# Normalisation moved from VectorE to ScalarE, token halves made straight from PSUM, and a new merged order of all stages

### What does this kernel compute?

```python
def _layernorm(x, axis=-1, eps=1e-05):
    m = jnp.mean(x, axis=axis, keepdims=True)
    v = jnp.var(x, axis=axis, keepdims=True)
    return (x - m) / jnp.sqrt(v + eps)

x = x + _L0_gnn_ref(_layernorm(x), adj, ...)   # attention over the graph
x = x + _L0_ffn_ref(_layernorm(x), ...)        # 8 experts, 512 hidden, top 2
x = x + _L1_gnn_ref(_layernorm(x), adj, ...)   # two convolutions, four LSTMs
x = x + _L1_ffn_ref(_layernorm(x), ...)        # 8 experts, 128 hidden, top 2
x = x + _L2_gnn_ref(_layernorm(x), ..., adj, ...)   # attention over edges
x = x + _L2_ffn_ref(_layernorm(x), ...)        # 16 experts, 256 hidden, top 2
x = x + _L3_gnn_ref(_layernorm(x), ..., adj, ...)   # three-hop convolution
x = x + _L3_ffn_ref(_layernorm(x), ...)        # 8 experts, 256 hidden, top 2
```

```python
for e in range(E):
    h = act(x @ W1[e] + b1[e])
    out = out + combine[..., e:e + 1] * (h @ W2[e] + b2[e])
```

### Which lines change?

A norm's normalised tokens are made by ScalarE as `rstd * x + shift`, with `shift = -mean * rstd` for each token. ScalarE negates the mean and GpSimd multiplies it by the reciprocal deviation. In the routing, ScalarE reads the turned tokens from PSUM twice (high half and fp32 copy), and VectorE makes the low half from PSUM in place of GpSimd. The costs that `merged` uses, `YIELD` (with a new term for each kind of stage) and `DELAY` are other numbers, so that all instructions stand in another order. The arithmetic of the matmuls is as it was.

```diff
 class Norm(Stage):
-    COSTS = ("V.8", "V.3", "G1.1", "V.3 v.7")
+    COSTS = ("V.8", "V.3", "G1.8 a.1", "A.3 a.6")
...
+    def act(self, act, t):
+        chip, side = self.chip, self.side
+        if t == 2:
+            act.wait_ge(self.stats_step, self.n * 2 + 2)
+            act.activation(side.minus_mean[:, :], side.means[:, :, 0], ACT.Copy, scale=-1.0).then_inc(self.negated, 1)
         if t == 3:
-            dve.wait_ge(self.rstd_step, self.n * 2 + 2)
+            act.wait_ge(self.rstd_step, self.n * 3 + 3)
             for b in range(GB):
-                dve.tensor_scalar(tile_of(side.xn, b), chip.graph(self.g, b), side.means[:, b, 0:1],
-                                  side.rstd[:, b:b + 1], ALU.subtract, ALU.mult)\
-                    .then_inc(self.xn_ready, 1)
+                act.activation(tile_of(side.xn, b), chip.graph(self.g, b), ACT.Identity,
+                               bias=side.shift[:, b:b + 1], scale=side.rstd[:, b:b + 1]).then_inc(self.xn_ready, 1)
...
             pool.tensor_tensor(side.rstd[:, :], side.var_eps[:, :], chip.const("minus_half"), ALU.pow)\
+                .then_inc(self.rstd_step, 1)
+            pool.wait_ge(self.rstd_step, self.n * 3 + 2)
+            pool.wait_ge(self.negated, self.n + 1)
+            pool.tensor_tensor(side.shift[:, :], side.minus_mean[:, :], side.rstd[:, :], ALU.mult)\
                 .then_inc(self.rstd_step, 1)
...
 class Routing(Stage):
-    TOKENS, EXPONENTIALS = 3, 6
-    COSTS = ("P.4", "V.6", "a.5 P.5", "g1.2 V.1", "V.3", "V.2", "A.1 V.8", "V1.6", "V1.4", "P.4", "A.5")
+    TOKENS, EXPONENTIALS = 2, 6
+    COSTS = ("P.4", "A1.1", "V.6 P.9", "V.1", "V.3", "V.2", "A.3 V1.1", "V1.1", "V.8", "P.2", "A.6")
...
     def act(self, act, t):
-        if t == 2:
-            self.turned.wait_taken(act)
-            act.activation(chip.tokens_high[g][:, :], self.xt[:, :], ACT.Copy).then_inc(self.high_ready, 1)
+        if t == 1:
+            self.turned.wait_filled(act)
+            act.activation(chip.tokens_high[g][:, :], self.turned.psum[:, :], ACT.Copy).then_inc(self.high_ready, 1)
+            act.activation(self.xt[:, :], self.turned.psum[:, :], ACT.Copy).then_inc(self.xt_ready, 1)
...
-    def pool(self, pool, t):
-        chip, g = self.chip, self.norm.g
-        if t == 3:
-            pool.wait_ge(self.high_ready, self.n + 1)
-            pool.tensor_tensor(chip.tokens_low[g][:, :], self.xt[:, :], chip.tokens_high[g][:, :].bitcast(F32),
-                               ALU.subtract).then_inc(self.low_ready, 1)
     def dve(self, dve, t):
-        if t == 1:
-            self.turned.wait_filled(dve)
-            dve.tensor_copy(self.xt[:, :], self.turned.psum[:, :]).then_inc(self.turned.taken, 1)
+        if t == 2:
+            dve.wait_ge(self.xt_ready, self.n + 1)
+            dve.tensor_tensor(chip.tokens_low[g][:, :], self.turned.psum[:, :], chip.tokens_high[g][:, :].bitcast(F32),
+                              ALU.subtract).then_inc(self.turned.taken, 1)
...
-YIELD = {"chains": [[0.25, 0.75], [-0.25, 0.0], [0.0, -0.75], [-0.5, -0.75]],
-         "mixtures": [[0.75, 0.0], [-0.5, -0.25], [-0.5, -0.5], [-0.25, -0.5]],
-         "tables": 1.0, "biases": 1.25, "splits": [1.25, 1.5, 1.5, 0.75]}
-DELAY = {"layer_one": 1.0, "tables": 8, "split2": 12.0, "split3": 56.0, "second": 8.0}
+YIELD = {"chains": [[0.25, 0.6], [0.0, 0.0], [0.0, 0.0], [-0.5, -0.75]],
+         "mixtures": [[0.0, 0.0], [-0.5, -0.5], [0.0, -0.25], [-0.1, 0.0]],
+         "tables": 0.8, "biases": 1.25, "splits": [1.5, 0.5, 2.35, 2.6], "stages": {"Up": 0.0, "Down": 0.5, "Spread": 0.0, "Hid": 0.0, "Scale": 0.0, "High": 0.0, "Low": 0.0, "Norm": 0.0, "Routing": 0.0, "Attention": -0.1, "Lstm": 0.0, "Edges": 0.0, "Hops": 0.15, "Convolutions": 0.0, "Tail": 0.25, "AddHidden": 0.15}}
+DELAY = {"layer_one": 17.0, "tables": 0, "split2": 33.0, "split3": 63.0, "second": 20.0}
...
-                if best is None or start + row.yields < best[0]:
-                    best = start + row.yields, ready, row
+                rank = start + row.yields + YIELD["stages"].get(type(stage).__name__, 0.0)
+                if best is None or rank < best[0]:
+                    best = rank, start, ready, row
```

More of the change, by code:

```diff
@@ L188, in __init__ @@
         self.rstd = self.sb("rstd", [P, GB])
+        self.minus_mean = self.sb("minus_mean", [P, GB])
+        self.shift = self.sb("shift", [P, GB])
         self.total = self.sb("total", [P, GB])
@@ L456, in __init__ @@
         self.rstd_step = side.sem("rstd_step")
+        self.negated = side.sem("mean_negated")
         self.xn_ready = side.sem("xn_ready")
@@ L488, in pool @@
                 .then_inc(self.rstd_step, 1)
-            pool.wait_ge(self.rstd_step, self.n * 2 + 1)
+            pool.wait_ge(self.rstd_step, self.n * 3 + 1)
             pool.tensor_tensor(side.rstd[:, :], side.var_eps[:, :], chip.const("minus_half"), ALU.pow)\
+                .then_inc(self.rstd_step, 1)
+            pool.wait_ge(self.rstd_step, self.n * 3 + 2)
+            pool.wait_ge(self.negated, self.n + 1)
+            pool.tensor_tensor(side.shift[:, :], side.minus_mean[:, :], side.rstd[:, :], ALU.mult)\
                 .then_inc(self.rstd_step, 1)
@@ L514 @@
     ticks = 15
-    COSTS = ("P.8", "g1.2 A.5", "P.8", "A.6", "P1.3", "A.5 V.6", "V.4", "V.6", "V.6", "A1.5", "P.8", "A.5 V.1",
-             "P1.7", "V1.1", "")
+    COSTS = ("P.4", "g1.3 A.5", "P.9", "A.6", "P1.3", "A.5 V.6", "V.4", "V.6", "V.6", "A1.5", "P.4", "A.5 V.1",
+             "P.9", "V1.1", "")
     def __init__(self, side, norm):
@@ L629, in __init__ @@
         self.turned, self.gated, self.turned_weights = b0.fill(), b1.fill(), b2.fill()
-        self.high_ready, self.low_ready = side.sem("tokens_high_ready"), side.sem("tokens_low_ready")
+        self.high_ready = side.sem("tokens_high_ready")
         self.top_step, self.exp_ready = side.sem("top_step"), side.sem("exp_ready")
@@ L635, in __init__ @@
         self.steps = 0
-        self.xt = side.work[0]
+        self.xt, self.xt_ready = side.work[0], side.sem("tokens_ready")
         self.A_END = 1 + self.full
@@ L640, in __init__ @@
         self.before = count_of(side, "route_steps", self.STEPS)
-        self.done = [self.turned_weights.done, (self.low_ready, self.n + 1)]
+        self.done = [self.turned_weights.done, self.turned.done]
     def wait_tokens(self, pe):
         pe.wait_ge(self.high_ready, self.n + 1)
-        pe.wait_ge(self.low_ready, self.n + 1)
+        self.turned.wait_taken(pe)
     def wait_weights(self, pe):
@@ L654, in pe @@
         if t == 2:
-            self.turned.wait_taken(pe)
+            pe.wait_ge(self.xt_ready, self.n + 1)
             self.gated.wait_free(pe)
@@ L684, in act @@
                            ACT.Copy).then_inc(self.turned_weights.taken, 1)
-    def pool(self, pool, t):
-        chip, g = self.chip, self.norm.g
-        if t == 3:
-            pool.wait_ge(self.high_ready, self.n + 1)
-            pool.tensor_tensor(chip.tokens_low[g][:, :], self.xt[:, :], chip.tokens_high[g][:, :].bitcast(F32),
-                               ALU.subtract).then_inc(self.low_ready, 1)
     def dve(self, dve, t):
-        chip, E, n = self.chip, self.layer.E, self.n
+        chip, g, E = self.chip, self.norm.g, self.layer.E
         logits = self.side.logits[:, :, 0:E]
-        if t == 1:
-            self.turned.wait_filled(dve)
-            dve.tensor_copy(self.xt[:, :], self.turned.psum[:, :]).then_inc(self.turned.taken, 1)
+        if t == 2:
+            dve.wait_ge(self.xt_ready, self.n + 1)
+            dve.tensor_tensor(chip.tokens_low[g][:, :], self.turned.psum[:, :], chip.tokens_high[g][:, :].bitcast(F32),
+                              ALU.subtract).then_inc(self.turned.taken, 1)
         if t == 3:
@@ L911, in costs @@
     def costs(self, k):
-        return [("A", 0.5)]
+        return [("A", 0.6)]
     def needs(self, k):
@@ L970, in costs @@
     def costs(self, k):
-        return [("G", 1.2) if self.mix.is_pooled(self.mix.units + k) else ("V", 0.6)]
+        return [("G", 1.25) if self.mix.is_pooled(self.mix.units + k) else ("V", 0.6)]
     def needs(self, k):
@@ L1032 @@
     chained = True
-    COSTS = ("A.5", "P.4", "V.8", "V.3", "G1.1", "V1.1", "V.6", "V.6", "V.6")
+    COSTS = ("A.5", "P.4", "V.8", "V.3", "G1.4", "V1.3", "V.6", "V.6", "V.6")
     def __init__(self, mixture):
@@ L1289, in costs @@
         if t == 0:
-            return [("P", 2.8)] if p == 1 else [("P", 2.0), ("A", 1.1)]
+            return [("P", 2.8)] if p == 1 else [("P", 2.0), ("A", 0.9 + 0.35 * p)]
         if part == 0:
@@ L1295, in costs @@
         if part == 2:
-            inputs = [("p", 1.8)] if t < self.UNIT and p > 1 else []
+            inputs = [("p", 1.4 + 0.2 * (p - 2))] if t < self.UNIT and p > 1 else []
             return [("V", 0.1 + 0.5 / p if t < self.UNIT else 0.3 + 1.8 / p)] + inputs
@@ L1397 @@
     ticks = 3
-    COSTS = ("V.6", "P.7", "V.6")
+    COSTS = ("V.6", "P.4", "V.6")
```

(13 more changed lines are left out.)

### What does the profiler show before the change?

The page is one execution under the profiler, slowest core; times in us unless marked ns, Lnnn a source line. Parts: engine busy times, 40 slices in busy tenths (PEclk is TensorE's granted clock), DMA queues, the critical chain, the costliest instruction groups (busy, mean ns, idle before and its releaser), DMA issues.

```text
span 553.1 us, 8671 instructions; the slowest of 8 cores (546.5 to 553.1 us)
## 1 busy us (share of the span) xinstructions
PE 460.3 (83%) x2049; PEld 338.5 (61%) x2049; DVE 389.2 (70%) x989; ACT 324.6 (59%) x594; POOL 190.3 (34%) x175
## 2 busy tenths in 40 slices
PE   1648899889997868768858878899999999987896
PEld 1536457656776757756537546576677676754664
DVE  3686998887775567675675454568976968896574
ACT  0624778668676466446515632656886657753684
POOL 3450453535431101031240112234454533543143
PEclk9999999999998898868777996989999999998799
DMA  8930000000000450000030000000000000000001
GB/s 245 316 117 2 0 2 1 1 1 2 1 1 1 125 181 0 2 1 1 1 116 38 0 2 0 2 1 1 1 1 2 0 1 2 0 2 1 2 1 38
DMA packets 2785, 16.72 MB, mean 30 GB/s; under 512 B 305, under 2 KB 305, under 8 KB 1074
## 3 DMA queue, kind: packets, MB, share of 16 engines
q1 hardware_dynamic: 2738, 16.18, 9.4%
HBM read 15.65 MB, written 0.52 MB: 29 GB/s over the span
## 4 chain that ended last, share of the span: by engine, by line
PE 56%; DVE 19%; issue 12%; ACT 8%; POOL 2%; DMA 1%; DVEq 1%; POOLq 0%; SPq 0%; ACTq 0%
PE group_psum L1024 6%; PE group_psum L875 6%; PE group_psum L1025 5%; PE group_psum L1026 5%; PE group_psum L877 5%; PE group_psum L876 5%; DVE group_work L948 3%; PE group_psum L904 3%; PE group_psum L507 2%; DVE group_hid_low L981 2%; ACT group_work L930 2%; PE group_psum L658 2%; DVE group_work L479 2%; PE group_psum L1275 2%; PE group_psum L1257 2%
## 5 line engine op out<-in xcount | busy, mean ns | idle before, releaser
L981 POOL TENSOR_TENSOR group_hid_low<-group_work,group_hid_high 128x512 fp32r<-128x512 f32 x88 | 118.4, 1346 | 200.2 <-ACT group_hid_high L964 200.0
L930 ACT ACTIVATE group_work<-group_psum,constants 128x512 f32<-128x512 f32 x176 | 119.5, 685 | 62.6 <-PE group_psum L877 35.0
L948 DVE TENSOR_TENSOR group_work<-group_work,group_psum 128x512 f32<-128x512 f32 x176 | 115.7, 681 | 38.0 <-PE group_psum L904 30.6
L964 ACT ACTIVATE group_hid_high<-group_work 128x512 fp32r<-128x512 f32 x176 | 107.2, 627 | 41.4 <-DVE group_work L948 41.1
L981 DVE TENSOR_TENSOR group_hid_low<-group_work,group_hid_high 128x512 fp32r<-128x512 f32 x88 | 68.4, 779 | 14.6 <-ACT group_hid_high L964 14.4
L875 PE MATMUL group_psum<-tokens_high,big_high 128*128 128x512 f32 x128 | 59.1, 462 | 5.8 <-ACT group_work L930 4.2
L1024 PE MATMUL group_psum<-group_hid_high,big_high 128*128 128x512 f32 x128 | 55.8, 436 | 5.3 <-DVE group_hid_low L981 3.7
L1025 PE MATMUL group_psum<-group_hid_low,big_high 128*128 128x512 f32 x128 | 51.3, 401 | 0.0
L877 PE MATMUL group_psum<-tokens_high,big_low 128*128 128x512 f32 x128 | 51.2, 400 | 0.0
L1026 PE MATMUL group_psum<-group_hid_high,big_low 128*128 128x512 f32 x128 | 51.1, 399 | 0.0
L876 PE MATMUL group_psum<-tokens_low,big_high 128*128 128x512 f32 x128 | 51.0, 398 | 0.0
(11 more groups left out here) (272 smaller groups left out, 912.7 us busy)
## 6 DMA issues: line engine op xcount, KB each, us to landing
big_raw<-in_experts SPq DMA_DIRECT2D x8, 1024.0 KB, 13.2
mid_raw<-in_lstm SPq DMA_DIRECT2D x2, 1024.0 KB, 22.8
mid_raw<-in_experts SPq DMA_DIRECT2D x2, 1024.0 KB, 8.5
small_raw<-in_experts SPq DMA_DIRECT2D x1, 1024.0 KB, 26.3
constants<-in_constants SPq DMA_DIRECT2D x1, 972.5 KB, 7.7
x_all<-in_x SPq DMA_DIRECT2D x2, 256.0 KB, 11.3
out<-x_all SPq DMA_DIRECT2D x2, 256.0 KB, 2.0
constants<-in_constants SPq DMA_DIRECT2D x1, 487.5 KB, 4.6
```

The source lines that it names most:

```text
L930: act.activation(mix.hidden(k), mix.side.up[k % mix.UPS][:, :], mix.layer.act, bias=self.chip.const(f"b1_{mix.layer.n}")[:, k:k + 1]).then ...
L948: dve.tensor_tensor(mix.hidden(k), mix.hidden(k), mix.side.spread[:, :], ALU.mult).then_inc(mix.scaled_ready, 1)
L964: act.activation(mix.halves(k)[0], mix.hidden(k), ACT.Copy).then_inc(mix.high_ready, 1)
L981: return engine.tensor_tensor(low, mix.hidden(k), high.bitcast(F32), ALU.subtract)
```

### What were the times without the change?

| what | value |
| --- | --- |
| time, median of 3 runs (lowest to highest) | 553.15 us (552.32 to 554.4) |
| the profiled execution's own time | 554.81 us |
| its span, slowest core (all cores) | 553.1 us (546.5 to 553.1) |
| PE busy | 460.3 us, 83% of the span |
| DVE busy | 389.2 us, 70% |
| ACT busy | 324.6 us, 59% |
| POOL busy | 190.3 us, 34% |
| mean granted TensorE clock of that core | 0.928 |
| the chain that ended last | PE 56%, DVE 19%, issue 12%, ACT 8%, POOL 2% |

### What was predicted before the run?

The prediction took TensorE to bound the kernel, busy for 460.3 of 553 us. Norm waits, routing and new order gave 553 - 4 - 1 - 4 = 544 us, between 531 and 558.

### Faster or slower?

New time over old: 0.972, so faster.

| what | before | after |
| --- | --- | --- |
| time, median | 552.79 us (552.32 to 554.4, 4 runs) | 537.94 us (537.45 to 538.77, 4 runs) |
| ratio | | 0.972 (95% interval 0.9692 to 0.9749) |
| profiled execution: slowest core's span | 553.1 us | 536.3 us |
| PE busy, and span less busy | 460.3 and 92.8 us | 453.7 and 82.6 us |
| DVE, ACT, POOL busy | 389.2, 324.6, 190.3 us | 365.4, 352.9, 186.3 us |

Executions in which one die ran at a lower granted clock than the other are left out of all times here. The kernel became 14.9 us faster; the forecast was 544 us, between 531 and 558. The span fell by 16.8 us: TensorE's idle time by 10.2 and its busy time by 6.6, with the same 2049 matmuls. The busy time is lower over all cores too: their mean is 449.8 us, and was 456.4.

What follows compares the result with a forecast made beforehand.

Steps and rivals of the forecast that it cites:

- TensorE's idle time of 93 us: Whole kernel: TensorE is busy for 460.3 of 553 us, leaving about 93 us idle to be won.
- only idle time can be won: Whole kernel: the change leaves TensorE's matmuls alone, so what can be won is its idle time, about 93 us.
- 4 us off the waits: Norms: ScalarE making the normalised tokens, about 309 ns each against VectorE's 456, takes 4 us off TensorE's waits.
- 0 to 2 us: Routing: experts start about 0.6 us earlier, gates about 0.5 us later; together a gain of 0 to 2 us.
- a tenth of 67 us, less 2 for a lower clock: New order: wins 6 us of idle time behind the first 50 us, less 2 us for a lower granted clock.
- The way to 561 us: ScalarE's norm operations and token copies queue behind mixtures' activations, 1 us more in 8 norms, order gives nothing; slower: 0.22.

### Why was the prediction right?

**The outcome.** The time was forecast as 544 us, between 531 and 558, and measured as 537.9 us, from 552.8. The way was forecast rightly, and TensorE's idle time of 93 us was read rightly. The terms of the sum were not right, and neither was the step that only idle time can be won: of the 16.8 us that the slowest core's span fell, 6.6 are TensorE's busy time with the same 2049 matmuls.

**The main cause is the new order of the instructions, not the operations.** With the order alone the kernel took 543.0 us in two runs, where before took 552.2 beside it; with the operations alone, in the old order, it took 563.3 us (ratio 1.0204, 1.0154 to 1.0254). In the new order the same operations bring 5 us, in the old one they cost 11. The two parts must be judged together: an order of in-order engines is made for the engine on which each piece of work stands.

**What the order does.** It lets one side's long mixture run while the other side goes through convolutions and LSTMs, where TensorE finds little work. The sides end their first mixtures 94 us apart, against 63 before, and the time in which neither has a mixture fell from 77.1 to 69.1 us. That this distance is a strong lever is supported by a change of one number of the order, which brought the sides to 48 us: 576.4 us, with 134.5 us without a mixture. That it brought 8 of the 15 us here is read from the two traces and was not isolated. The other part is the start, 44.1 to 38.0 us. Before, VectorE did steps of the edge tables ahead of the addition of the attention's result, which stood ready for 5.6 us; now it is added 0.7 us after its matmuls. With the order alone the start is 40.9 us, so that some 3 of the 6 us come only with the new operations. Putting five delays of the order back alone lost 7.6 us, all of it before the first mixture's end, 2.7 us of it in the start.

**The step "4 us off the waits" by the norm on ScalarE was too large.** It was worked out with 309 ns for each operation, from another 128x128 activation; measured are 484 ns. With the norm alone put back on VectorE the kernel took 539.1 us, 1.1 us more, with intervals that overlap. The wait of the transposes fell from 18.7 to 11.1 us, but in the old order it stayed at 18.5 us with the norm on ScalarE, and in the new order it is 15.9 us with the norm on VectorE: ScalarE shortens it by 4.8 us, only in the new order. That bought almost nothing, since in the mean of the cores TensorE's idle time fell by 3.6 us and its busy time grew by 3.4. The row used for the price had no operand for each partition. The activations of 128x128 show the steps: 309 ns for a tanh without one, 393 ns for the attention's exponential with a bias for each token, 484 ns with bias and scale. The Trainium skill, "ScalarE: Activation LUTs", section "What ACT_TABLE_LOAD costs", states 186 ns and 0.833 ns for each column, and about 93 ns more for each operand of [128,1]. Worked out from that page, an estimate is 479 ns here, and the trace agrees with a median of 482.

**The step "0 to 2 us" by the routing was too small by the slowest core.** Without the norm's part, the new way to make the token halves brought about 4 us: 543.0 us with both old operations and 539.1 us with the old norm alone, in the same order. The first figure rests on two runs, and in both its slowest core is 5 us above the mean of the eight. By that mean the halves brought 1.2 us, which is within the step.

**The step "a tenth of 67 us, less 2 for a lower clock" by the order was too small.** The order alone brought 9.3 us where 4 were given, and most of it in another way than by idle time: in the mean of the cores TensorE's idle time fell by 2.7 us and its busy time by 10.9 us for the same matmuls. Some 4 of these 10.9 us are the second layer's mixture. Its matmuls on the expert weights took 46.3 us before, 42.1 us with the order alone and 41.8 us with the whole change, also in the mean of the cores. This mixture now runs behind a stretch in which TensorE is busy for 91% of the time (73% before), at a granted clock of 0.88 instead of 0.76. That the denser stretch is the reason is read from two traces. The clock did take something back elsewhere: it is 0.86 in the first 50 us, where it was 1.00, and the new operations raise TensorE's busy time by 4.3 us in the new order. The mean clock hardly moved, 0.932 to 0.927 over the cores: it is an average over time, and tells little of the clock under the costly matmuls.

**The way to 561 us came true in another kernel, and by another mechanism.** The prediction's strongest rival was that the new operations queue behind others on ScalarE, with 1 us more in each of 8 exposed norms. With the old order the kernel did take 563.3 us, but the wait of the transposes behind the norm was 18.5 us there, as before (18.7), so the nearness of the two numbers is luck. The waits that grew were VectorE's, 28.8 us in front of ScalarE's copy, and ScalarE's, 21.3 us in front of the mean; of the 8.0 us more in the cores' mean span 4.7 were TensorE's busy time.

**Left open:** how the 11 us of the operations in the old order divide between norm and routing, which of the five delays matters, and why the same matmuls take TensorE longer with the new operations than with the old ones in the new order.

### What carries over to other kernels?

When two independent streams share in-order engines, ask first where neither has dense work: that time showed here both as idle time of TensorE and, at a lower granted clock, as more busy time, and one number of the order that brought the streams together cost 38.5 us. Moving an operation to another engine and making the order anew are one change; with the old order the move cost 11 us and with the new one it brought 5 by the slowest core and 1.6 in the mean of the cores. A shorter wait of TensorE is not yet time: 4.8 us less of it brought 1.1 us or less, as the busy time grew. Take the price of an activation from a row with the same number of operands for each partition.

### What did the runs show of the hardware that was not expected?

- The VectorE subtract-multiply of 128x128 takes 331 ns at least, 341 ns in the median and up to 1318 ns in the trace of before, and a ScalarE operation of the same shape 477 to 498 ns throughout. Four in a row took 1.64 to 1.66 us on ScalarE; on VectorE 1.1 us, or about 2 us (1.88 to 2.09) where a GpSimd subtraction ran beside them. The Trainium skill, "SBUF — State Buffer", section "Who interferes with whom", states that VectorE in a two-port mode and GpSimd block each other fully while ScalarE waits for nobody. The ranges agree with that; no run here isolated it.
- The order alone, with the same operations, moved the time from 537.9 to 594.0 us, and about half of that is TensorE's busy time for the same matmuls: with the old yields it was busy 480.7 us (453.7) at a mean granted clock of 0.871 (0.918), and idle 112.1 us (82.6).
